# Selecting the tokens of the third cross attention: rank by token on VectorE, or flags by key counted on TensorE

### What is the reference?

```python
rw = jnp.einsum('bsd,od->bs', query_seq, router_w)      # one score per token
top_w, top_idx = jax.lax.top_k(rw, 64)
resampled = jnp.take_along_axis(query_seq, top_idx[:, :, None], axis=1)
q = jnp.einsum('bcd,ed->bce', resampled, q_w)
# ... attention of the 64 queries over 512 keys, att [B, 64, 128]
src = att * top_w[:, :, None]
out = jnp.zeros_like(query_seq).at[jnp.arange(B)[:, None], top_idx].set(src)
```

### What was edited?

The scores come from one matmul of hT with the router's weights repeated in 128 columns, so that each partition gets the scores of all tokens; ScalarE and VectorE copy them to SBUF. A token's own score is read from the diagonal as before. The comparisons now have the key, the token that may stand ahead, on the partitions, and the token that is ranked along the row. Two bf16 flags are written: the key's score is larger (on GpSimd for the first four batches, on VectorE for the last four), and the scores are the same and the key comes first (VectorE). TensorE multiplies the flags with a matrix of ones, which adds them up over the keys and leaves each rank on all partitions. Comparing the rank with the partition's slot gives selT; TensorE turns it into sel. The projection of the queries is moved ahead of the counting. The weight table swaps router_row for router_wide (128 columns as before) and slot (128 columns) for lane (1 column).

```diff
 @ph.block.tensor
-            pe.wait_ge(diagonal, 1)
             for g in range(4):
-                last = pe.matmul(m.banks[:, g, :], m.ones[:, :], wide(m.h)[:, g * 512:(g + 1) * 512], start=True, stop=True)
-            last.then_inc(spread, 1)
-            ...
+                pe.matmul(m.banks[:, g, :], w["router_wide"], m.hT[:, g * 512:(g + 1) * 512], start=True,
+                          stop=True).then_inc(spread, 1)
+            pe.wait_ge(spread_out, 4)
             ...  # the 16 matmuls of the queries, as before
             last.then_inc(queries, 1)
+            for b in range(B):
+                pe.wait_ge(tied, b + 1)
+                if b < POOLED:
+                    pe.wait_ge(over_pool, b + 1)
+                else:
+                    pe.wait_ge(over_dve, b - POOLED + 1)
+                for n, (part, t) in enumerate((part, t) for part in (over, tie) for t in range(QT)):
+                    last = pe.matmul(counts[b // 2][:, (b % 2) * S:(b % 2 + 1) * S], m.onesb[:, :], part[:, b, t, :],
+                                     start=n == 0, stop=n == 3)
+                last.then_inc(counted, 1)
+            for g in range(4):
+                pe.wait_ge(picked, g + 1)
+                for t in range(4):
+                    at = (4 * g + t) * P
+                    last = pe.transpose(counts[g][:, t * P:(t + 1) * P], selT[:, at:at + P], m.k["ident"])
+                last.then_inc(turned, 1)
+        @ph.block.gpsimd
+        def _(pool):
+            pool.wait_ge(owned, 1)
+            for b in range(POOLED):        # POOLED = 4
+                for t in range(QT):
+                    last = larger(pool, b, t)
+                last.then_inc(over_pool, 1)
 @ph.block.vector
-            ...  # scores, diagonal, comparisons, sums and sel, all on VectorE
+            turn_out_dve(dve, m, scores, spread, spread_out)
+            dve.wait_ge(spread_out, 4)
+            st.done(dve.tensor_tensor(product, m.o[:, :, :], ident, ALU.mult))
+            dve.tensor_reduce(m.route[:, :], product, AX_X, ALU.add).then_inc(owned, 1)
+            dve.wait_ge(owned, 1)
+            for b in range(B):
+                for t in range(QT):
+                    last = dve.scalar_tensor_tensor(out=tie[:, b, t, :], in0=scores[:, b * S:(b + 1) * S],
+                                                    scalar=m.route[:, QT * b + t:QT * b + t + 1], in1=earlier[:, t, :],
+                                                    op0=ALU.is_equal, op1=ALU.mult)
+                last.then_inc(tied, 1)
+                if b >= POOLED:
+                    for t in range(QT):
+                        last = larger(dve, b, t)
+                    last.then_inc(over_dve, 1)
+            for g in range(4):
+                dve.wait_ge(counted, 2 * (g + 1))
+                dve.tensor_scalar(selT[:, g * 512:(g + 1) * 512], counts[g], w["lane"], None, ALU.is_equal).then_inc(picked, 1)
             dve.wait_ge(queries, 1)
             ...  # the rope factors on the queries, into m.h, as before
+            for g in (1, 3):
+                dve.wait_ge(turned, g + 1)
+                dve.tensor_copy(sel.rearrange("p t c -> p (t c)")[:, g * 512:(g + 1) * 512], counts[g]).then_inc(second_out, 1)
 @ph.block.scalar
-            turn_out_act(act, m, selT, turned, copied)
+            turn_out_act(act, m, scores, spread, spread_out)
+            for g in (0, 2):
+                act.wait_ge(turned, g + 1)
+                act.activation(sel.rearrange("p t c -> p (t c)")[:, g * 512:(g + 1) * 512], counts[g],
+                               ACT.Copy).then_inc(first_out, 1)

+        def larger(eng, b, t):
+            return eng.tensor_scalar(over[:, b, t, :], scores[:, b * S:(b + 1) * S], m.route[:, QT * b + t:QT * b + t + 1], None,
+                                     ALU.is_lt)
```

More of the change, by code:

```diff
@@ L53 @@
     "L1x": [("wq", C), ("wk", C), ("wv", C), ("wo", C), ("bq", 1), ("bk", 1), ("bv_row", C), ("bo_row", C)],
-    "L2x": [("wq", C), ("wk", C), ("wv", C), ("wo", C), ("router_row", C), ("l2_ropeq", QT * C),
-            ("l2_ropek", SK), ("own_head", L2_HEADS // 2), ("slot", 2 * L2_CAP), ("earlier", QT * S)],
+    "L2x": [("wq", C), ("wk", C), ("wv", C), ("wo", C), ("router_wide", P), ("l2_ropeq", QT * C),
+            ("l2_ropek", SK), ("own_head", L2_HEADS // 2), ("lane", 1), ("earlier", QT * S)],
     "L3x": [("wq", CHUNKS_L3 * C), ("wk", CHUNKS_L3 * C), ("wv", CHUNKS_L3 * C), ("wo", CHUNKS_L3 * C),
@@ L1956, in select_phase @@
     with Phase(nc, "L2x_select") as ph:
[L1957 to L1961, removed]
@@ L1962, in select_phase @@
-        ident = m.k["ident"].unsqueeze(1).broadcast_to([P, TILES, P])
+        (steps, spread, spread_out, owned, tied, over_pool, over_dve, counted, picked, turned, first_out, second_out,
+         queries) = (ph.sem(n) for n in ("steps", "spread", "spread_out", "owned", "tied", "over_pool", "over_dve", "counted",
+                                         "picked", "turned", "first_out", "second_out", "queries"))
+        scores = wide(m.o)
+        flags = m.kT[:, :, :].rearrange("p c n -> p (c n)").bitcast(BF16).rearrange("p (k b t i) -> p k b t i", k=2, b=B, t=QT)
@@ new lines, in select_phase @@
+        over, tie = flags[:, 0], flags[:, 1]
+        product = m.v[:, :, :].rearrange("p c n -> p (c n)")[:, 0:TOK].rearrange("p (t c) -> p t c", c=P)
+        ident = m.k["ident"].unsqueeze(1).broadcast_to([P, TILES, P])
+        earlier = w["earlier"].rearrange("p (t i) -> p t i", t=QT)
+        counts = [m.pT[:, 0, :], m.pT[:, 1, :], m.pO[:, :, :, :].rearrange("p a b n -> p (a b n)"), m.pG[:, :]]
+        POOLED = 4
+        def larger(eng, b, t):
+            return eng.tensor_scalar(over[:, b, t, :], scores[:, b * S:(b + 1) * S], m.route[:, QT * b + t:QT * b + t + 1], None,
+                                     ALU.is_lt)
@@ L1964, in _ @@
         @ph.block.tensor
         def _(pe):
-            pe.wait_ge(diagonal, 1)
             for g in range(4):
-                last = pe.matmul(m.banks[:, g, :], m.ones[:, :], wide(m.h)[:, g * 512:(g + 1) * 512], start=True,
-                                 stop=True)
-            last.then_inc(spread, 1)
[L1971 to L1975, removed]
@@ L1976, in _ @@
-            pe.wait_ge(copied, 4)
+                pe.matmul(m.banks[:, g, :], w["router_wide"], m.hT[:, g * 512:(g + 1) * 512], start=True,
+                          stop=True).then_inc(spread, 1)
+            pe.wait_ge(spread_out, 4)
             for g in range(4):
@@ L3026 @@
     causal_tables = [causal, l3_cos[by8], l3_cos[by8] / np.sqrt(f(8)), l3_sin[by8], l3_sin[by8] / np.sqrt(f(8))]
-    chosen_tables = [tile2(l2_rope(S) / np.sqrt(f(8))), l2_rope(SK).T, part[:, None] // 8 % 8 == np.arange(8)[None], rows(np.tile(np.arange(L2_CAP), 2)),
-                     tile2(k_at < q_at)]
+    chosen_tables = [tile2(l2_rope(S) / np.sqrt(f(8))), l2_rope(SK).T, part[:, None] // 8 % 8 == np.arange(8)[None], part[:, None] % L2_CAP,
+                     tile2(q_at < k_at)]
     packs = {
@@ L3036 @@
                   rows(L1x["bv"]), rows(L1x["bo"])],
-        "x_L2x": [L2x["q_w"].T, L2x["kv_w"][:C].T, L2x["kv_w"][C:].T, L2x["out_w"].T, rows(L2x["router_w"]),
+        "x_L2x": [L2x["q_w"].T, L2x["kv_w"][:C].T, L2x["kv_w"][C:].T, L2x["out_w"].T, np.repeat(L2x["router_w"].reshape(C, 1), P, axis=1),
                   *chosen_tables],
```

### Where does the old version spend its time?

How to read it: one execution, slowest core, us unless ns; L and a number is a source line. 1 busy time by engine, 2 the same in 40 slices (tenths; PEclk the granted TensorE clock), 3 DMA queues, 4 the chain that set the end, 5 groups by cost and what they waited for, 6 DMA issues and landing times. The chain is left out here.

```text
span 2691.8 us, 41906 instructions
## 1 busy us (share of the span) xinstructions
PE 2024.8 (75%) x14328; PEld 1256.2 (47%) x14329; DVE 1507.6 (56%) x3591; ACT 1222.6 (45%) x2855; POOL 1103.1 (41%) x1086
## 2 busy tenths in 40 slices
PE   3892588757874888769369958499999999649837
PEld 1442256525652232347247734256666666425425
DVE  5666776467655777434565443445555555567533
ACT  1562368336741566613124322266666666414412
POOL 2320786049711333044100034166767676435222
PEclk7896799869986799979779878699999999869958
DMA  5730000020002432012110012300000000033102
GB/s 144 84 37 6 1 1 1 1 95 1 1 1 51 81 47 40 13 44 57 42 53 1 1 57 64 102 19 1 1 1 1 1 1 1 1 36 47 18 25 60
DMA packets 80028, 83.71 MB, mean 31 GB/s; under 512 B 13984, under 2 KB 75168, under 8 KB 78784
## 3 DMA queue, kind: packets, MB, share of 16 engines
q1 hardware_dynamic: 67568, 59.82, 11.4%
q0 software_dynamic: 10528, 20.44, 2.3%
q10 hardware_dynamic: 1728, 0.79, 0.2%
HBM read 42.39 MB, written 19.05 MB: 23 GB/s over the span
## 5 line engine op out<-in xcount | busy, mean ns | idle before, releaser
L2282 POOL TENSOR_SCALAR L3x_prob<-L3x_prob,L3x_inverse 128x512 f32<-128x512 f32 x256 | 396.2, 1567 | 183.2 <-DVE L3x_inverse L2460 183.2
L2422 DVE CUSTOM_DVE_ANT_0 L3x_prob<-L3x_pS,L3x_mask_now 128x512 f32<-128x512 f32 x256 | 166.0, 686 | 147.8 <-PE L3x_pS L2290 147.8
L2367 ACT ACTIVATE L3x_prob<-L3x_prob,L3x_row_top 128x512 f32<-128x512 f32 x256 | 183.1, 716 | 73.0 <-DVE L3x_row_top L2422 73.0
L922 DVE TENSOR_REDUCE L1x_row_top<-L1x_pS 128x2 f32<-128x1024 f32 x128 | 155.1, 1223 | 61.5 <-PE L1x_pS L737 61.1
L866 ACT ACTIVATE L1x_prob_by_key<-L1x_pX 128x512 f32<-128x512 f32 x256 | 146.0, 597 | 89.4 <-PE L1x_pX L744 85.5
L2303 PE MATMUL L3x_pT<-const,L3x_prob 128*128 128x128 f32 x1024 | 136.8, 277 | 11.0 <-POOL L3x_prob L2282 11.0
L2290 PE MATMUL L3x_pS<-L3x_kT,L3x_qT 64*128 64x512 f32 x512 | 128.7, 621 | 0.0
L2303 PEld LDWEIGHTS L3x_pT<-const,L3x_prob 128*128 128x128 f32 x1024 | 115.2, 142 | 25.7 <-POOL L3x_prob L2282 15.0
L2359 PE MATMUL L3x_pO<-L3x_probT,L3x_v 128*64 128x256 f32 x1024 | 125.6, 388 | 0.7 <-ACT L3x_o_turned L2408 0.7
L1805 ACT ACTIVATE L0f_prob<-L0f_prob,L0f_row_top 128x128 f32<-128x128 f32 (+1 forms) x256 | 106.5, 422 | 38.4 <-DVE L0f_row_top L1868 37.8
L2429 DVE COPY L3x_probT<-L3x_pT 128x512 f32<-128x512 f32 x128 | 88.5, 692 | 39.3 <-PE L3x_pT L2303 39.1
(11 more groups left out here) (504 smaller groups left out, 5301.7 us busy)
## 6 DMA issues: line engine op xcount, KB each, us to landing
L0x_key_stack<-xw SPq DMA_DIRECT2D x48, 128.0 KB
L1x_key_stack<-xw SPq DMA_DIRECT2D x96, 64.0 KB
L3f_stacks<-L3f_qk_part SPq DMA_DIRECT2D x96, 64.0 KB
fw<-in_f_L3f SPq DMA_DIRECT2D x1, 4483.5 KB
fw<-in_f_L1f POOLq DMA_DIRECT2D x1, 4359.0 KB
fw<-in_f_L0f POOLq DMA_DIRECT2D x1, 3890.0 KB
fw<-in_f_L2f SPq DMA_DIRECT2D x1, 3460.0 KB, 11.7
L0x_query_stack<-xw SPq DMA_DIRECT2D x42, 64.0 KB
```

The costliest lines, as they stand in the source:

```text
L922: dve.tensor_reduce(m.top[:, g % 3, at:at + 2], m.pS[:, j % 2, :].rearrange("p (t k) -> p t k", k=SK), AX_X, ALU.max, negate=True).then_in ...
L2282: pool.tensor_scalar(prob(u, h, t), prob(u, h, t), m.inverse[:, u % 2, h, t:t + 1], None, ALU.mult).then_inc(a.normed, 1)
L2367: act.activation(prob(u, h, t), prob(u, h, t), ACT.Exp, scale=-1.0, bias=m.top[:, u % 2, h, t:t + 1], accum_out=m.total[:, u % 2, h, t:t + ...
L2422: dve.tensor_tensor_reduce(prob(u, h, t), m.pS[:, 2 * t + h, :], m.mask_now[:, b % 2, :], -1.0, 3.0e38, ALU.add, ALU.min, accum_out=m.top[ ...
```

### How fast was the old version?

| what | before |
|---|---|
| time, median of 3 | 2705.88 us |
| time of the profiled execution | 2693.54 us |
| its span in the trace | 2691.8 us |
| granted TensorE clock, mean share of full speed | 0.872 |
| PE busy | 2024.8 us (75%) |
| DVE busy | 1507.6 us (56%) |
| ACT busy | 1222.6 us (45%) |
| POOL busy | 1103.1 us (41%) |

### What was predicted before the run?

VectorE's chain was taken to set nearly all of the 55.7 us selection phase; 6.0 + 0.7 + 4.6 + 9.3 + 6.5 = 27.1 us plus 1.5 for hand-overs gave 28.6, 27 us saved: 2678 us, range 2669 to 2687.

### What happened to the run time?

The edit saved 1.1% of the run time.

The changed kernel takes 2671.26 us (median of 4 runs, 2667.24 to 2676.08) against 2706.34 us before (median of 4, 2700.48 to 2706.85): ratio 0.9888, 95% interval 0.9870 to 0.9906, 35.1 us less.

What follows compares the result with a forecast made beforehand.

Steps and rivals of the forecast that it cites:

- a spread at the faster clock: In the selection: the spread, priced at up to 6.0 us, runs faster; this or shorter hand-overs would give 2 to 3 us more.
- shorter hand-overs between engines: In the selection: hand-overs shorter than thought; this or a faster spread would give 2 to 3 us more.
- VectorE sets nearly all of the 55.7 us before, with six passes of 2048 columns: Selection before, 1321.45 to 1377.1: six passes of 2.29 us, sixteen comparisons of 0.69, three 4096-column passes of 4.42.
- The wide passes go, one for one: Selection: the three 4096-wide VectorE passes, 4.42 us each, are removed, all on the path.
- The scores' passes go: Selection: most of the 2048-wide VectorE passes, 2.29 us each, are removed, all on the path.
- Turn and projection fall beside VectorE's work: Selection: the query projection and the turns of sel run beside VectorE, adding nothing to the sum.
- The spread, the diagonal, the picks, the rope pass and the copies, priced from other rows: Selection after: spread at most 6.0 us, copy 0.7, diagonal 2 x 2.3; picks, rope pass and two copies 6.5.
- the 1.5 us set aside for hand-overs: Selection after: allowance of some 1.5 us for hand-overs between engines, taking the sum from 27.1 to 28.6 us.
- Comparisons of 9.3 us on VectorE, GpSimd's eight hidden in 6.4: Selection: 16 ties at 0.43 us and 8 larger-than at 0.3 on VectorE; GpSimd's eight at about 0.8 beside them.
- TensorE's counts keep pace batch by batch, and GpSimd's work is hidden: Selection: TensorE's counts follow the comparisons without delay; GpSimd's 6.4 us hides beside VectorE's 9.3.
- The way to the other side, GpSimd's comparison into bf16 at 5.5 us: Selection: eight such comparisons take 44 us, 35 more than VectorE's 9.3, kernel at 2714 us; slower given 0.02.
- What the selection gains goes to the end one for one, and nothing else changes: Selection between two barriers, no transfer outlasting it: the 27 us saved there goes to the kernel's end one for one.

### Why was the prediction right, and where its sum was short?

The time was forecast at 2678 us (2669 to 2687); 2671.26 was measured, inside the range. The main cause was named and sized: the selection is a phase between two barriers in which VectorE does one pass after another, and what leaves that chain leaves the kernel's time. From the last copy of hT to the attention's first matmul (the stretch, below) the trace went from 57.4 to 30.1 us, 27.3 us less; the forecast was 27. That the time still fell into the range is in part luck. What the forecast named for a lower time was a spread at the faster clock, or shorter hand-overs between engines, 2 to 3 us. In the trace behind the 27.3 us the spread took 5.81 us, near the 6.0 of the forecast, and what took the median lower came from outside the selection. In a repeat of the changed kernel the spread ran at a granted clock of 1.00, took 3.67 us and brought 2.4 us, as the forecast had it; that repeat's median was 2664.53 us.

- *VectorE sets nearly all of the 55.7 us before, with six passes of 2048 columns.* Read too roughly: the trace has seven such passes, and TensorE held the phase for 14.4 us of it (6.1 of the spread, 8.3 of turn and projection). The forecast after the change did not use the count.
- *The wide passes go, one for one.* Right. With the counting alone put back on VectorE the stretch took 44.5 us, 14.4 more than with the change; masking, adding and reducing 128 x 4096 stood in it with 13.4 us. It is the largest part. The ties are now masked in the instruction that compares them, the addition happens as TensorE accumulates both flags, and the sum over keys is a matmul with ones that runs beside VectorE.
- *The scores' passes go.* Right. With them put back alone the stretch was 36.2 us, 6.1 more.
- *Turn and projection fall beside VectorE's work.* Right. The projection ran beside the diagonal, and the turn ended inside the rope pass (at 1352.27, the pass from 1350.85 to 1353.13). With the projection put behind the turn again the stretch was 33.7 us, 3.6 more, with a wait of 2.88 us in front of the rope pass.
- *The spread, the diagonal, the picks, the rope pass and the copies, priced from other rows.* Right within 0.3 us: 6.6 for spread and copy (forecast 6.7), 4.6 for the diagonal (4.6), 6.8 for the rest (6.5). The whole chain, from the spread to the last copy, took 28.3 us against 28.6; that agreement is helped by the 1.5 us set aside for hand-overs, which make up for comparisons priced 1.1 us too low.
- *Comparisons of 9.3 us on VectorE, GpSimd's eight hidden in 6.4.* Mis-sized: 10.4 and 8.3 us. What failed is the assumption that both engines work at their own rates beside each other. From start to start a tie took 0.51 us on average beside GpSimd (5.07 us for ten) and 0.40 without it, a larger-than 0.40 to 0.43 beside it and 0.26 without; at the undisturbed rates VectorE's 24 flags would have taken 8.5 us. The slowing is uneven: of the sixteen ties the median took 473 ns and the longest 699, and without GpSimd all took 476 to 485. GpSimd needed 1.04 us for 256 columns where half of its 1.57 us for 512 was assumed. The Trainium skill's page "GPSIMD Engine Reference", section 1 (Specifications), says that GpSimd shares its SBUF interfaces with VectorE and contends with VectorE instructions that have two SBUF inputs or run in a 2-port mode; the ties have two SBUF inputs, and the trace agrees (0.51 against 0.40 us). Which case the larger-than is, with one tensor input, no run shows.
- *TensorE's counts keep pace batch by batch, and GpSimd's work is hidden.* Not quite. TensorE takes the batches in order and waited 1.11 us for the last flags of GpSimd (at 1345.72); the five counts from there on ran one behind the other until 1350.15, at a granted clock of 0.50, and the last pick waited 0.57 us for its count. With GpSimd left out, VectorE made all 32 flags in 10.5 us, no pick waited, and the rope pass began 13.2 us after the first comparison, against 13.6 with the split.
- *The way to the other side, GpSimd's comparison into bf16 at 5.5 us.* It did not come: 1.04 us.
- *What the selection gains goes to the end one for one, and nothing else changes.* This is the step that failed: the sum closed at the barrier, and the medians moved by 35.1 us (37.7 in a repeat). About 6 us of the rest lie in the attention behind, whose code is the same. Between two table loads of ScalarE it took 164.6 and 164.5 us in two traces of the kernel before, 158.6 and 158.6 in two of the changed one. The difference is TensorE's granted clock near its end: over 30 us it averaged 0.60 of full speed before and 0.76 after, and the same work took 25.5 us of TensorE and then 19.0. Another 1.3 us lie between the attention's first matmul and the first of those table loads (7.5 us before, 6.2 after): its first matmul pair took 2.04 and then 1.10 us, at a granted clock of 0.50 and 1.00. In the means of the two traces of each kernel the selection gives 28.3 us, the attention's beginning 1.3 and its tail 6.0, 35.6 us together, while the spans differ by 32.2: ahead of the selection the changed kernel took 3.1 us longer, behind the attention 0.3. Phases whose code is the same differ by as much between two traces of the kernel before, 1.5 us ahead and 6.6 behind. So the three stretches are of the size of the 35.1 us, but phases outside them vary by as much as is to be explained, and a part of the 8 us may be such scatter.

What decides the clock's level in that tail is not settled. It is not the counting on TensorE as such: with only the projection moved back the attention took 164.6 us, with only the old scores 158.2, without GpSimd 162.1. The Trainium skill's page "TensorE: Matmul & The Clock Gate", Part 1, calls the ramp of the clock variable from run to run, since the gate's rhythm does not start with the kernel; no run here shows that this is the cause. The 6 us are best counted as a gain that came with this placement: with the projection moved back, which makes the stretch 3.6 us longer, they were gone.

### What carries over to other kernels?

When one engine runs a chain of full-width passes between two barriers, price each pass from its row and ask which can be fused into a neighbour, done by accumulating, or given to TensorE as a matmul with ones; here the undisturbed parts came out within 0.3 us of their rows. Before splitting a chain between VectorE and GpSimd, price both engines at the rates they have beside each other, and compare with VectorE alone; here the split brought nothing in its phase. Where the time moves by more than the phase that was edited, look at the granted clock of the next phase before crediting the rest to the edit; here the attention behind, with the same code, took 158.2 to 164.6 us as its last 30 us ran at a mean of 0.77 to 0.60.

### What had not been expected of the hardware

- Single durations of short VectorE instructions can't be added. Without GpSimd the groups (mean ns of one) are:

```profile
L2007 DVE SCALAR_TENSOR_TENSOR W_kT<-o,route,xw 128x256 bf16<-128x256 f32 x16 | 7.0, 479 | 0.0
L1966 DVE TENSOR_SCALAR W_kT<-o,route 128x256 bf16<-128x256 f32 x16 | 4.9, 346 | 0.0
```

  Sixteen of each by these means are 13.2 us; from the first start to the start of what follows they took 10.5, so in the records neighbours overlap by some 0.08 us.
- GpSimd's comparison of 256 columns took 1.04 us beside VectorE, a two-input product of the same width 0.83 us in another phase.
- The same attention took 158.2 to 164.6 us in eight traces. In its last 30 us the granted clock averaged 0.60 where it took 164.4 to 164.6, 0.65 where it took 162.1, and 0.76 or 0.77 where it took 158.2 to 158.6.
- The local attention of the first layer, ahead of the change, took 288.8 us in one trace of the kernel before and 293.3 in another, at a mean granted clock of 0.85 and 0.81; the changed kernel's first trace had 293.4 at 0.81. Such 4.5 us come and go without any edit.
